# Whole 1 MB loads for the first key and x blocks, two result adds ahead of S2, and 12 dummy matmuls in a Strassen-type attention kernel

### Which function is being tuned?

```python
# x: (128, 64, 1024) f32, adj: (128, 64, 64), weights: (1024, 1024) f32
output = einsum('bni,io->bno', x, weight)
q = einsum('bni,io->bno', x, wq)
k = einsum('bni,io->bno', x, wk)
alpha = einsum('bno,bmo->bnm', q, k)
alpha = maximum(alpha, 0) * (adj != 0)
alpha = softmax(alpha, axis=1)
y = einsum('bnm,bmo->bno', alpha, output)
result = layernorm(x + y)          # eps 1e-5
```

### Which lines change?

The two (weight, x) block pairs of K P1 and K P2, and x_raw22 and x_raw12, are each loaded with one transfer of 1 MB instead of four of 256 KB. The splits of a pair are then made in the order w0 to w3, x0 to x3 instead of w0, x0, w1, x1 and so on, on both ScalarE and VectorE, and TensorE's waits follow that order. VectorE adds chunks 0 and 1 of K's C11 between S3 and S2 instead of behind S2. TensorE issues 12 dummy matmuls at the start instead of 4.

```diff
@@ -14,6 +14,9 @@
 C = H // P
 T = ROW_TILES // 2
 EPS = 1e-5
+PARTS = (range(C),)
+FIRST_SPLITS = [("w", c) for c in range(C)] + [("x", c) for c in range(C)]
+WARM = 12
 KIB = 1024
 HALF_BLOCK = 4 * C * H
 BLOCK_KIB = C * H * 4 // KIB
@@ -156,10 +159,9 @@
 
         w_landed = {b: sem(f"w_landed{b}") for b in (A11, A12, A21, A22)}
         a21_again = sem("a21_again")
-        w_first = [[sem(f"w_first{n}_{c}") for c in range(C)] for n in range(2)]
-        x_first = [[sem(f"x_first{n}_{c}") for c in range(C)] for n in range(2)]
-        x22_landed = [sem(f"x22_landed{c}") for c in range(C)]
-        x12_landed = [sem(f"x12_landed{c}") for c in range(C)]
+        w_first = [[sem(f"w_first{n}_{g}") for g in range(len(PARTS))] for n in range(2)]
+        x_first = [[sem(f"x_first{n}_{g}") for g in range(len(PARTS))] for n in range(2)]
+        x22_landed, x12_landed = sem("x22_landed"), sem("x12_landed")
         q_p1_landed = sem("q_p1_landed")
         first_hi, first_low = [sem(f"first_hi{n}") for n in range(2)], [sem(f"first_low{n}") for n in range(2)]
         w_hi_made, w_lo_made, x_hi_made, x_lo_made = sem("w_hi_made"), sem("w_lo_made"), sem("x_hi_made"), sem("x_lo_made")
@@ -178,6 +180,16 @@
         var_ready, rstd_ready, shift_ready, normed = sem("var_ready"), sem("rstd_ready"), sem("shift_ready"), sem("normed")
         rows_stored, last_half, last_added, half_normed = sem("rows_stored"), sem("last_half"), sem("last_added"), sem("half_normed")
 
+        def part_of(c):
+            return [c in part for part in PARTS].index(True)
+
+        def split_place(what, c):
+
+            return FIRST_SPLITS.index((what, c)) + 1
+
+        def both_split(c):
+            return max(split_place("w", c), split_place("x", c))
+
         def done(w, k, o=C - 1):
 
             return C * place_in_order(w, k) + o + 1
@@ -233,18 +245,19 @@
                 sp.dma_start(dst[:, :, :], weights[w][part, half]).then_inc(landed, 16)
 
 
-            for c in range(C):
-                sp.dma_start(w_raw[REGION[K][A11]][:, c, :], weights[K][0, 0, :, c, :]).then_inc(w_first[0][c], 16)
-                sp.dma_start(x_raw11[:, c, :], x_t[0, 0, :, c, :]).then_inc(x_first[0][c], 16)
-            for c in range(C):
-                sp.dma_start(w_raw[REGION[K][A12]][:, c, :], weights[K][1, 0, :, c, :]).then_inc(w_first[1][c], 16)
-                sp.dma_start(x_raw21[:, c, :], x_t[1, 0, :, c, :]).then_inc(x_first[1][c], 16)
+            for g, part in enumerate(PARTS):
+                cs = slice(part.start, part.stop)
+                sp.dma_start(w_raw[REGION[K][A11]][:, cs, :], weights[K][0, 0, :, cs, :]).then_inc(w_first[0][g], 16)
+                sp.dma_start(x_raw11[:, cs, :], x_t[0, 0, :, cs, :]).then_inc(x_first[0][g], 16)
+            for g, part in enumerate(PARTS):
+                cs = slice(part.start, part.stop)
+                sp.dma_start(w_raw[REGION[K][A12]][:, cs, :], weights[K][1, 0, :, cs, :]).then_inc(w_first[1][g], 16)
+                sp.dma_start(x_raw21[:, cs, :], x_t[1, 0, :, cs, :]).then_inc(x_first[1][g], 16)
             load_w(Q, A11, q_p1_raw, q_p1_landed)
             load_w(K, A21, w_raw[REGION[K][A21]], w_landed[A21])
             load_w(K, A22, w_raw[REGION[K][A22]], w_landed[A22])
-            for c in range(C):
-                sp.dma_start(x_raw22[:, c, :], x_t[1, 1, :, c, :]).then_inc(x22_landed[c], 16)
-                sp.dma_start(x_raw12[:, c, :], x_t[0, 1, :, c, :]).then_inc(x12_landed[c], 16)
+            sp.dma_start(x_raw22[:, :, :], x_t[1, 1]).then_inc(x22_landed, 16)
+            sp.dma_start(x_raw12[:, :, :], x_t[0, 1]).then_inc(x12_landed, 16)
 
             for w in (K, Q, V):
 
@@ -376,7 +389,7 @@
 
 
             pe.wait_ge(idle_set, 1)
-            for n in range(4):
+            for n in range(WARM):
                 nc.tensor.matmul(psum[:, 7, :2 * P], idle[:, :P], idle[:, :], start=True, stop=True)
 
 
@@ -390,17 +403,17 @@
             for c in range(C):
                 if c == 0:
 
-                    pe.wait_ge(first_hi[P1], 2)
+                    pe.wait_ge(first_hi[P1], both_split(0))
                     for o in range(C):
                         passes(K, P1, o, 0, psum[:, chain_bank(K, o), :], True, False, True, which=PASSES[:1])
-                pe.wait_ge(first_low[P1], 2 * (c + 1))
+                pe.wait_ge(first_low[P1], both_split(c))
                 for o in range(C):
                     if c == 0:
                         passes(K, P1, o, 0, psum[:, chain_bank(K, o), :], False, False, True, which=PASSES[1:])
                     else:
                         first_step(P1, o, c)
             for c in range(C // 2):
-                pe.wait_ge(first_low[P2], 2 * (c + 1))
+                pe.wait_ge(first_low[P2], both_split(c))
                 for o in range(C):
                     first_step(P2, o, c)
             pe.wait_ge(first_low[P2], 2 * C)
@@ -502,11 +515,13 @@
                 copy(x_op[k][:, HI, :, :], x_sum[k][:, :, :]).then_inc(x_hi_made, 1)
 
             for k, a, xr in ((P1, A11, x_raw11), (P2, A12, x_raw21)):
-                for c in range(C):
-                    act.wait_ge(w_first[k][c], 16)
-                    copy(w_hi[k][:, c, :], w_raw[REGION[K][a]][:, c, :]).then_inc(first_hi[k], 1)
-                    act.wait_ge(x_first[k][c], 16)
-                    copy(x_op[k][:, HI, c, :], xr[:, c, :]).then_inc(first_hi[k], 1)
+                for what, c in FIRST_SPLITS:
+                    if what == "w":
+                        act.wait_ge(w_first[k][part_of(c)], 16)
+                        copy(w_hi[k][:, c, :], w_raw[REGION[K][a]][:, c, :]).then_inc(first_hi[k], 1)
+                    else:
+                        act.wait_ge(x_first[k][part_of(c)], 16)
+                        copy(x_op[k][:, HI, c, :], xr[:, c, :]).then_inc(first_hi[k], 1)
 
             def high_v(b, t):
 
@@ -740,21 +755,25 @@
 
             for k, a, xr in ((P1, A11, x_raw11), (P2, A12, x_raw21)):
                 lo = low_of(K, k)
-                for c in range(C):
-                    dve.wait_ge(first_hi[k], 2 * c + 1)
-                    low(lo[:, c, :], w_raw[REGION[K][a]][:, c, :], w_hi[k][:, c, :]).then_inc(first_low[k], 1)
-                    dve.wait_ge(first_hi[k], 2 * c + 2)
-                    low(x_op[k][:, LO, c, :], xr[:, c, :], x_op[k][:, HI, c, :]).then_inc(first_low[k], 1)
+                for what, c in FIRST_SPLITS:
+                    dve.wait_ge(first_hi[k], split_place(what, c))
+                    if what == "w":
+                        low(lo[:, c, :], w_raw[REGION[K][a]][:, c, :], w_hi[k][:, c, :]).then_inc(first_low[k], 1)
+                    else:
+                        low(x_op[k][:, LO, c, :], xr[:, c, :], x_op[k][:, HI, c, :]).then_inc(first_low[k], 1)
 
             low_w(Q, P1)
             make_s3(K)
+            add_chunk(K, C11, 0)
+            add_chunk(K, C11, 1)
             make_s2(K)
-            add_block(K, C11)
-
-
+            add_chunk(K, C11, 2)
+            add_chunk(K, C11, 3)
+
+
+            dve.wait_ge(x22_landed, 16)
+            dve.wait_ge(x12_landed, 16)
             for c in range(C):
-                dve.wait_ge(x22_landed[c], 16)
-                dve.wait_ge(x12_landed[c], 16)
                 sub(x_sum[P7][:, c, :], x_raw22[:, c, :], x_raw12[:, c, :]).then_inc(t3_made, 1)
                 if c == 1:
                     low_w(K, P6)
```

### Where does the old version spend its time?

One profiled execution on the slowest core, in us unless ns is written; L12 is line 12 of the kernel. 1 busy time (PEld: TensorE's weight loads), 2 busy tenths in 40 slices (PEclk: granted clock), 3 DMA queues, 4 the chain that ended last, 5 costly groups with the idle time before them and its releaser, 6 DMA issues.

```text
span 283.3 us, 3230 instructions; the slowest of 8 cores (272.3 to 283.3 us)
## 1 busy us (share of the span) xinstructions
PE 260.6 (92%) x1342; PEld 212.7 (75%) x1342; DVE 157.3 (56%) x171; ACT 101.4 (36%) x114; POOL 28.7 (10%) x28
## 2 busy tenths in 40 slices
PE   5599284999999999999999999999999999999991
PEld 3478163888888888888888788888888788888770
DVE  0344159979914575855113046419759146479684
ACT  1353423252753820221515402031433715465123
POOL 0000000000000000000000010000004631358111
PEclk9999986899999999999999999999999999999997
DMA  5998986000430425000204213100412403052215
GB/s 43 201 198 206 274 336 225 0 0 2 149 110 38 149 67 231 0 2 0 112 38 148 83 67 142 45 0 2 148 57 91 150 0 148 14 210 107 117 63 233
DMA packets 8077, 29.81 MB, mean 105 GB/s; under 512 B 896, under 2 KB 896, under 8 KB 6272
## 3 DMA queue, kind: packets, MB, share of 16 engines
q1 hardware_dynamic: 7920, 29.36, 32.2%
q10 hardware_dynamic: 144, 0.26, 0.2%
HBM read 25.43 MB, written 4.19 MB: 105 GB/s over the span
## 4 chain that ended last, share of the span: by engine, by line
PE 81%; SPq 6%; DMA 6%; DVE 2%; issue 2%; ACT 1%; POOLq 0%; POOL 0%; DVEq 0%
PE psum L292 74%; DMA q_p_raw<-w_q 6%; PE psum L340 3%; PE psum L319 3%; SPq L237 2%; SPq L240 2%; SPq L238 1%; SPq L241 1%; PE psum L347 1%; DVE q_p_lo L587 1%; DVE w_raw L587 1%; ACT w_hi L471 1%; ACT rows L529 0%; DVE k_c L584 0%; POOLq L49 0%
## 5 line engine op out<-in xcount | busy, mean ns | idle before, releaser
L292 PE MATMUL psum<-x_op,w_hi 128*128 128x512 f32 x448 | 143.2, 402 | 15.4 <-DVE x_op L587 5.4
L292 PEld LDWEIGHTS psum<-x_op,w_hi 128*128 128x128 f32 x448 | 86.4, 195 | 35.6 <-DVE x_op L587 6.5
L587 DVE TENSOR_TENSOR w_lo<-w_raw,w_hi 128x2048 fp32r<-128x2048 f32 (+1 forms) x21 | 42.2, 2009 | 58.2 <-ACT w_hi L471 58.0
L292 PE MATMUL psum<-w_hi,x_op 128*128 128x512 f32 (+1 forms) x240 | 71.2, 380 | 0.0
L292 PE MATMUL psum<-x_op,w_lo 128*128 128x512 f32 x176 | 69.0, 392 | 0.0
L471 ACT ACTIVATE w_hi<-w_raw 128x2048 fp32r<-128x2048 f32 (+1 forms) x26 | 39.5, 1518 | 76.3 <-PE psum L292 43.9
L292 PEld LDWEIGHTS psum<-w_hi,x_op 128*128 128x128 f32 x240 | 44.1, 188 | 9.6 <-issue 1.4
L292 PE MATMUL psum<-w_lo,x_op 128*128 128x512 f32 (+1 forms) x120 | 45.0, 375 | 0.0
L292 PEld LDWEIGHTS psum<-x_op,w_lo 128*128 128x128 f32 x176 | 33.4, 190 | 7.1
L292 PEld LDWEIGHTS psum<-w_lo,x_op 128*128 128x128 f32 x120 | 22.6, 188 | 4.1
L587 DVE TENSOR_TENSOR w_raw<-w_raw,w_raw 128x2048 f32<-128x2048 f32 x9 | 20.6, 2286 | 0.2
(11 more groups left out here) (55 smaller groups left out, 167.3 us busy)
## 6 DMA issues: line engine op xcount, KB each, us to landing
w_raw<-w_q SPq DMA_DIRECT2D x5, 1024.0 KB, 4.9
w_raw<-w_v SPq DMA_DIRECT2D x5, 1024.0 KB, 4.9
rows<-x SPq DMA_DIRECT2D x8, 512.0 KB, 3.7
out<-rows SPq DMA_DIRECT2D x7, 512.0 KB, 2.7
x_raw<-x_t SPq DMA_DIRECT2D x12, 256.0 KB, 10.5
w_raw<-w_k SPq DMA_DIRECT2D x3, 1024.0 KB, 17.9
w_raw<-w_k SPq DMA_DIRECT2D x8, 256.0 KB, 9.5
q_p_raw<-w_q SPq DMA_DIRECT2D x1, 1024.0 KB, 17.5
```

The source lines that it names most:

```text
L292: step = nc.tensor.matmul(dst[:, cols], left, right, start=first and (wp, xp) == PASSES[0], stop=last and (wp, xp) == PASSES[-1], skip_gro ...
L587: return nc.vector.tensor_tensor(dst, a, b, ALU.subtract)
```

### How fast was the old version?

| | us |
|---|---|
| median of 3 runs (lowest, highest) | 289.75 (288.4, 290.04) |
| span of the profiled execution, slowest core (1) | 283.3 |
| span of the fastest core (6) | 272.3 |
| busy on core 1: PE, DVE, ACT | 260.6, 157.3, 101.4 |
| first real matmul on core 1 | 10.22 |
| first matmul of Q P1 on core 1 | 46.25 |
| waits of TensorE in the first 60 us, core 6 | 5.2 (first x piece), 2.6 (C11 adds) |

### Did it help?

The kernel now needs 3.1% less time.

| | before | after |
|---|---|---|
| median, same chip, 4 runs each | 289.6 us (288.4 to 290.04) | 280.48 us (279.84 to 280.79) |
| ratio | | 0.9685 (0.9644 to 0.9726) |
| span of the slowest core in the trace | 283.3 us | 278.0 us (core 6) |
| span of the fastest core in the trace | 272.3 us | 274.4 us |
| first low pass of K P6 on TensorE, mean of 8 cores | 55.3 us (49.1 to 60.1) | 47.6 us (46.1 to 49.9) |

A forecast was written before the change was run, and what follows sets the result against it. The slowest core was held by its first loads, then by TensorE. Q P1 6.8 us earlier plus 2 us of clock, less perhaps 1 us at P6, made about 8 us: 281.5 us, range 276.5 to 287.

The forecast's parts named there:

- Whole blocks move faster: First eight transfers at the start: made whole, they run nearer 350 GB/s than the 206 GB/s of the split blocks.
- TensorE starts 5 us later: Start of the kernel: first pair (2 MB) lands at about 14 us, TensorE starts near 15 us instead of 10.2 us.
- The 5.4 us wait for the last x piece goes: Ahead of P2: the second pair lands long before P2 needs it, so TensorE's 5.4 us wait for x_raw21 goes.
- The 4.6 us wait for the C11 adds shrinks to about 0.5 us: Ahead of Q P1: two adds before S2 take off half of the 4.69 us pair; S3 can run under P2.
- 2 us come back from the clock in Q P1: In Q P1: without idle time of TensorE the clock stays up, 2 us more gained.
- 1 us goes back in a wait of P6: At P6: perhaps 1 us lost, as its operands need 13 us of VectorE behind the adds.
- The dummies give at most 1.5 us: At the start: the extra dummies end before the first operand and give at most 1.5 us of clock.
- The sum, about 8 us: Whole forecast gain: 6.8 us from Q P1 starting earlier, 2 us from the clock, less perhaps 1 us at P6.
- the slowest core gains most: Across cores: a core that waited less before gains less, so the slowest core may change; no size given.

### Why was the prediction right, and where its terms were off?

The forecast was 281.5 us and the measured time 280.48 us, against 289.6 us before. (P1, P2 and P6 are block products of the key projection K, Q P1 is the third product that TensorE runs; C11 is the result block of K that VectorE must add out of PSUM before Q P1 can use its banks, and S2 and S3 are sums of weight blocks that VectorE makes.) The main cause of the gain is the rate of the first loads. With 256 KB pieces the four slow cores moved 182 to 201 GB/s from 5 to 20 us and 161 to 198 GB/s from 20 to 30 us with the DMA queues about 90% busy; as whole 1 MB blocks the same data moved at 297 to 312 GB/s from 5 to 20 us and 329 to 350 GB/s from 20 to 30 us on every core of both traces of the changed kernel. With only the first pairs put back into 256 KB pieces, all else of the change kept, the gain fell to 1.6 us (281.7 against 283.28 us); with 512 KB pieces it was 8.0 us (275.24 us) on the same chip. With the whole loads alone, adds and dummies as before, the kernel took 291.94 us on a chip where the kernel before took 300.01 us, 8.1 us less.

- **Whole blocks move faster.** Forecast from a later stretch (350 GB/s from 35 to 40 us against 206). Right: 342 GB/s. The stretch was a weak witness, though: besides 1 MB blocks it carried 256 KB pieces of x_raw22 and x_raw12 (issued from 26.2 us on, 14 to 16 us to landing), and the neighbouring core was by then moving only 236 GB/s at a share of 0.75. The Trainium skill, page "DMA: Bandwidth & Descriptors", section "Bandwidth", advises batches of 1 MiB and more; the runs here agree: with 256 KB pieces 1.6 us of the gain were left, with 512 KB pieces 8.0 us.
- **TensorE starts 5 us later.** This term was mis-sized. The forecast took the first pair of blocks (weight and x) to land at 14 us. Its x block landed at 11.3 us on core 6, and the first real matmul ran at 10.7 to 12.4 us, 0.3 to 2 us later than before (10.1 to 10.7 us). The 5 to 10 us stretch, 100 GB/s on core 1 before, has 246 to 298 GB/s with whole blocks.
- **The 5.4 us wait for the last x piece goes.** Right, on every core.
- **The 4.6 us wait for the C11 adds shrinks to about 0.5 us: by 2.3 us as two adds pass S2, and by the rest as S3 runs under P2.** The size was nearly right, the half of it that was laid to the adds was not. The wait is gone altogether, and it is gone with the adds behind S2 as well (291.84 us against 300.01 us for the kernel before on that chip). It hung on the load of Q P1's weight: its low part and S3 stand ahead of the adds on VectorE, at 38.61 us before and at 27.94 us now. Alone, with the old loads, moving the adds took 2.4 us (297.6 us); this does not add to the 8.1 us of the loads, since both shorten the same wait.
- **2 us come back from the clock in Q P1.** Right: from the first low pass of Q P1 to that of P6 it took 12.9 us on core 1 before, where TensorE came out of a 4.6 us wait at a granted clock of 0.50 (1.2 GHz) and kept it from 46.25 to 51 us, and 10.9 us on core 6 after, at 1.00 (2.4 GHz).
- **1 us goes back in a wait of P6.** Did not happen: in the first 60 us there is no wait behind the start on any core. The forecast took VectorE to need 13 us for P6 behind the adds, which no line that it names shows; it needed 9.8 us (38.96 to 48.78 us on core 6 after, and as long before).
- **The dummies give at most 1.5 us.** With 12 instead of 4 P6 is reached 1.2 to 1.4 us earlier in the mean of the cores; of that 0 to 0.8 us could be seen in the time.
- **Not foreseen: a lower clock in P1 and P2.** From 20 to 35 us the granted clock of all cores was 0.82 to 0.84 in the trace after, where it had been 0.86 to 1.00, and 0.91 to 0.92 from P6 to 80 us. With it the two traces show only 5.3 of the 9.1 us, which would have spoiled any sum from them alone. It is no part of the change: with the old loads and only the two adds moved the clock from 20 to 35 us was 0.79 to 0.83 too, and on another chip most cores of the changed kernel ran behind P6 at 1.00; in its one run there with all cores at a mean of 0.985 or more it took 272.73 us against 283.4 us for the kernel before.

The sum, about 8 us, is a sum up to P6, and there the gain was 10.2 us: the core that reaches P6 last did so at 60.1 us before (core 1) and at 49.9 us after (core 2). On these cores TensorE started 3.3 us sooner than forecast, and P1 and P2 took 26.8 us instead of 24; the third product began at 38.5 us instead of 39.5 us, its clock gave 2.5 us instead of 2 (with the two matmuls ahead of its first low pass), and the 1 us in P6 did not come. Of the 10.2 us 9.1 us are in the measured times; where the rest went is open, as the four timed runs before have no trace. That the forecast lies within 1 us of the measured time is in part luck: the start and the length of P1 and P2 were each off by about 3 us, in opposite directions.

That the slowest core gains most was foreseen in part. Before, P6 was reached anywhere between 49.1 and 60.1 us, as the cores of a pair got unequal rates: from 20 to 30 us core 6 got 349 GB/s and core 7 161. After, both get 342 GB/s, and P6 comes at 46.1 to 49.9 us on all cores. The metric follows the slowest.

### To carry to other kernels

Where the first transfers hold the kernel at high queue share and low rate, compare them with the rate of larger transfers later in the same trace, on both cores of the pair: a later stretch can be fast only because the neighbour is done. Here the higher rate outweighed the later start that a whole block seems to cost. Before crediting a wait to the order of instructions on the engine named, look at what stands ahead in that engine's order and what that waited for; here the wait for the adds was one for a load. And split traces at a fixed point of the program: a difference behind it at another granted clock can belong to the execution, and a second pair of traces decides.

### What did the runs show of the hardware?

- The rate of a queue-bound stretch with all cores loading rose with the size of the transfers, and with it of the rows: with 256 KB transfers (2 KB rows) 182 to 240 GB/s per core from 5 to 20 us, with 512 KB (4 KB rows) 220 to 282, with 1 MB (8 KB rows) 293 to 312, at shares of 0.88 to 1.01. The share alone does not show the loss. The packets of the whole kernel fell from 8077 to 5485 for the same 29.81 MB.
- Of two neighbouring cores the one with the small pieces lost. From 20 to 30 us core 6, in its 1 MB blocks, got 349 GB/s and core 7, still in its 256 KB pieces, 161 (together 510); with both in small pieces they got 213 and 132 from 5 to 10 us and 240 each from 10 to 15 us, and with both in whole blocks each got 342 (together 684). When core 6 was all but done (46 GB/s), from 40 to 45 us, core 7 moved 356 GB/s, most of it 256 KB pieces by the sum of its bytes. The Trainium skill, page "HBM Reference", section "Specifications (TRN2)", states about 716 GB/s for a pair of cores; the 684 GB/s lie just below it. Why small pieces lose beside a loading neighbour was not tried.
- The granted clock settled at 0.81 to 0.83 for long stretches in the same kernel in some executions and not in others: two cores ran from P6 to 80 us at 0.81 while six ran at 1.00. The Trainium skill, page "TensorE: Matmul & The Clock Gate", section "Seeing it yourself", names a peak-current limit that takes the whole die to 13/16 of the clock, which is 0.81; the level agrees with the rows, the reach does not: cores 2 and 3 ran at 0.81 and cores 0 and 1 of the same die at 1.00. What brings it in one execution and not in the next was not settled.
